# First mixer of a graph network: sums taken two tiles later, attention results formed in rows

## The edit

In the first block the chunk copy goes and the loops are written out tile by tile. TensorE adds the sums of tile t-2 after the key-value product and query piece of tile t; value tiles carry a column of ones for each half, so each sum has 129 columns instead of 257. The zeros are bfloat16. In the second block the queries are the stationary operand and the context with four key-sum columns (132 columns) the moving one, so results and their 8 normalisers come out in rows; TensorE turns them, ScalarE copies them out of PSUM and TensorE projects them, two and four tiles behind. GpSimd adds the bias. Names of new semaphores are left out of the diff.

```diff
 with ExitStack() as mix:
...
-context = mix.enter_context(nc.sbuf_tensor("context", [128, 2, 128], F32))
-key_sums = mix.enter_context(nc.sbuf_tensor("key_sums", [128, 2, 128], F32))
+context = mix.enter_context(nc.sbuf_tensor("context", [128, 2, 128 + 4], F32))
 with ExitStack() as phase, nc.Block() as block:
     def s(name, shape, dt=F32):
...
-    vx = s("vx", [P, TG, C + 1])
-    zeros = s("zeros0", [P, 512])
+    vx = s("vx", [P, TG, 2, 129])
+    zeros = s("zeros0", [P, 129], BF16)
...
+    Q_PIECES = [(g * NG + first, n, m) for g in range(G) for first, n in HALVES for m in range(2)]
+    q_after = {t: [4 * (t // TG) + t % TG] if t % TG < 4 else [] for t in range(T)}
...
     @block.tensor
     def _(pe):
...
+        def add_sums(t):
+            pe.wait_ge(kx_ready, t + 1)
+            for c in range(2):
+                last = nc.tensor.matmul(ps[:, 6 + c, 0:129], kx[:, t % TG, c * 128:(c + 1) * 128],
+                                        vx[:, t % TG, c, :], start=False, stop=True, skip_group_check=True)
+            last.then_inc(sums_done, 1)
-            pe.wait_ge(chunk_in, g + 1)
         pe.wait_ge(masked, 7)
         for c in range(2):
+            nc.tensor.matmul(ps[:, 6 + c, 0:129], zeros[:, 0:128], zeros[:], start=True, stop=True,
+                             skip_group_check=True)
+        pe.wait_ge(landed, 32)
+        for t in range(T):
+            if t >= 4:
+                pe.wait_ge(kx_ready, t - 3)
+            for c in range(2):
+                last = nc.tensor.matmul(ps[0:P, 2 + t % 4, :], xnT[:, c, t * P:(t + 1) * P], wkv[:, c, :],
+                                        start=(c == 0), stop=(c == 1))
+            last.then_inc(kv_done, 1)
+            for piece in q_after[t]:
+                first, n, m = Q_PIECES[piece]
+                if piece >= 2:
+                    pe.wait_ge(q_out, piece - 1)
-                pe.wait_ge(kv_out, g * TG + (j + TG + 1))
                 for c in range(2):
+                    last = nc.tensor.matmul(ps[:, piece % 2, 0:n], wq[:, c, m * 128:(m + 1) * 128],
+                                            xnT[:, c, first:first + n], start=(c == 0), stop=(c == 1))
+                last.then_inc(q_done, 1)
+            if t >= 2:
+                add_sums(t - 2)
+        add_sums(T - 2)
+        add_sums(T - 1)
...
     @block.scalar
     def _(act):
...
+        act.wait_ge(masked, 7)
+        for t in range(T):
+            j = t % TG
+            act.wait_ge(kv_done, t + 1)
+            nc.scalar.activation(kneg[:, j, :], ps[0:P, 2 + t % 4, 0:C], ACT.Relu,
+                                 scale=-1.0).then_inc(k_neg_out, 1)
+            nc.scalar.activation(vx[:, j, :, 0:128],
+                                 ps[0:P, 2 + t % 4, C:2 * C].rearrange("p (a n) -> p a n", a=2),
+                                 ACT.Copy).then_inc(kv_out, 1)
+            act.wait_ge(k_neg_out, t + 1)
+            nc.scalar.activation(kex[:, j, :], kneg[:, j, :], ACT.Exp, scale=-1.0).then_inc(kv_out, 1)
+            for piece in q_after[t]:
+                n = Q_PIECES[piece][1]
+                act.wait_ge(q_done, piece + 1)
+                nc.scalar.activation(neg[:, piece % 4, 0:n], ps[:, piece % 2, 0:n], ACT.Relu,
+                                     scale=-1.0).then_inc(q_neg_out, 1)
+                act.wait_ge(q_neg_out, piece + 1)
+                nc.scalar.activation(ex[:, piece % 4, 0:n], neg[:, piece % 4, 0:n], ACT.Exp,
+                                     scale=-1.0).then_inc(q_exp_out, 1)
...
     @block.vector
     def _(dve):
...
-            nc.vector.tensor_copy(xc[:], xnT[:, :, ds(g * NG, NG)]).then_inc(chunk_in, 1)
...
+        for t in range(T):
+            j = t % TG
+            dve.wait_ge(kv_out, 2 * t + 2)
+            nc.vector.scalar_tensor_tensor(kx[:, j, :], ps[0:P, 2 + t % 4, 0:C], 0.0, kex[:, j, :],
+                                           ALU.max, ALU.add).then_inc(kx_ready, 1)
+            for piece in q_after[t]:
+                first, n, m = Q_PIECES[piece]
+                dve.wait_ge(q_exp_out, piece + 1)
+                nc.vector.scalar_tensor_tensor(qT[:, m, first:first + n], ps[:, piece % 2, 0:n], 0.0,
+                                               ex[:, piece % 4, 0:n], ALU.max, ALU.add).then_inc(q_out, 1)
+        dve.wait_ge(sums_done, T)
         dve.wait_ge(masked, 7)
+        heads = block_mask[:].rearrange("p (h d) -> p h d", h=4)[:, :, 0]
         for c in range(2):
+            nc.vector.tensor_tensor(context[:, c, 0:128], ps[:, 6 + c, 0:128], block_mask[:], ALU.mult)
+            nc.vector.tensor_scalar(context[:, c, 128:132], heads, ps[:, 6 + c, 128:129], None, ALU.mult)
...
 with ExitStack() as phase, nc.Block() as block:
...
-    rden = s("rden0", [128, 4, 313])
...
+    den = s("den0", [P, TG, 2, 4])
+    att = s("att_rows0", [P, TG, C])
+    attT = s("att_cols0", [128, TG, 2, P])
...
+    @block.gpsimd
+    def _(pool):
+        pool.wait_ge(landed, 32)
+        for g in range(G):
+            x_g = xres[:, g * TG:(g + 1) * TG, :]
+            nc.gpsimd.tensor_tensor(x_g, x_g, bproj[:].unsqueeze(1).to_broadcast([P, TG, C]),
+                                    ALU.add).then_inc(biased, 1)
     @block.tensor
     def _(pe):
...
+        for i in range(T + 4):
+            if i < T:
+                if i >= 2:
+                    pe.wait_ge(att_rows, i - 1)
                 for m in range(2):
+                    last = nc.tensor.matmul(ps[0:P, i % 2, m * 132:(m + 1) * 132],
+                                            qT[:, m, i * P:(i + 1) * P], context[:, m, :],
+                                            start=True, stop=True)
+                last.then_inc(att_done, 1)
+            t = i - 2
+            if 0 <= t < T:
+                pe.wait_ge(att_rows, t + 1)
+                if t >= 2:
+                    pe.wait_ge(attT_out, t - 1)
                 for c in range(2):
+                    last = nc.tensor.transpose(ps[:, 2 + t % 2, c * P:(c + 1) * P],
+                                               att[:, t % TG, c * 128:(c + 1) * 128], ident[0:P, 0:P])
+                last.then_inc(turned, 1)
+            t = i - 4
+            if t >= 0:
+                if t == 0:
+                    pe.wait_ge(landed, 32)
+                pe.wait_ge(attT_out, t + 1)
+                if t >= 4:
+                    pe.wait_ge(rows_out, t - 3)
+                for c in range(2):
+                    last = nc.tensor.matmul(ps[0:P, 4 + t % 4, 0:C], attT[:, t % TG, c, :], wproj[:, c, :],
                                             start=(c == 0), stop=(c == 1))
                 last.then_inc(rows_done, 1)
+    @block.scalar
+    def _(act):
+        for t in range(T):
+            act.wait_ge(turned, t + 1)
+            if t >= TG:
+                act.wait_ge(rows_done, t - TG + 1)
+            nc.scalar.activation(attT[:, t % TG, :, :].rearrange("p c n -> p (c n)"),
+                                 ps[:, 2 + t % 2, 0:2 * P], ACT.Copy).then_inc(attT_out, 1)
...
     @block.vector
     def _(dve):
...
-            nc.vector.tensor_tensor(x_g, x_g, bproj[:].unsqueeze(1).to_broadcast([P, TG, C]),
...
+        for i in range(T + 6):
+            if i < T:
+                j = i % TG
+                dve.wait_ge(att_done, i + 1)
+                if i >= TG:
+                    dve.wait_ge(turned, i - TG + 1)
+                sums = ps[0:P, i % 2, 0:2 * 132].rearrange("p (a n) -> p a n", a=2)
+                step(nc.vector.tensor_scalar(den[:, j, :, :], sums[:, :, 128:132], 1e-6, None, ALU.max))
+                step(nc.vector.reciprocal(den[:, j, :, :], den[:, j, :, :]))
+                nc.vector.tensor_tensor(att[:, j, :].rearrange("p (a h d) -> p a h d", a=2, h=4),
+                                        sums[:, :, 0:128].rearrange("p a (h d) -> p a h d", h=4),
+                                        den[:, j, :, :].unsqueeze(3).to_broadcast([P, 2, 4, DH]),
+                                        ALU.mult).then_inc(att_rows, 1)
+            t = i - 5
+            if 0 <= t < T:
+                dve.wait_ge(biased, t // TG + 1)
                 dve.wait_ge(rows_done, t + 1)
+                nc.vector.tensor_tensor(xres[:, t, :], ps[0:P, 4 + t % 4, 0:C], xres[:, t, :],
+                                        ALU.add).then_inc(rows_out, 1)
+            t = i - 6
+            if t >= 0:
+                dve.wait_ge(rows_out, t + 1)
+                nc.vector.bn_stats(norm_stats[:, t, :], xres[:, t, :])
...
```

More of the change, by code:

```diff
@@ L1576, in graph_kernel @@
                     wkv = s("wkv0", [128, 2, 2 * C])
-                    xc = s("xc0", [128, 2, NG])
                     neg = s("q_neg", [128, 4, 313])
@@ L1582, in graph_kernel @@
                     kx = s("kx", [P, TG, C])
-                    vx = s("vx", [P, TG, C + 1])
-                    zeros = s("zeros0", [P, 512])
+                    vx = s("vx", [P, TG, 2, 129])
+                    zeros = s("zeros0", [P, 129], BF16)
```

(84 more changed lines are left out.)

## The computation

```python
q = jnp.einsum('bnc,oc->bno', x, Wq).reshape(B, N, h, d).transpose(0, 2, 1, 3)
kv = jnp.einsum('bnc,oc->bno', x, Wkv).reshape(B, N, 2, h, d)
k = kv[:, :, 0].transpose(0, 2, 1, 3)
v = kv[:, :, 1].transpose(0, 2, 1, 3)
q = jax.nn.elu(q) + 1.0
k = jax.nn.elu(k) + 1.0
k_sum = k.sum(axis=2)
D_inv = 1.0 / jnp.maximum(jnp.einsum('bhnd,bhd->bhn', q, k_sum), 1e-06)
context = jnp.einsum('bhnd,bhne->bhde', k, v)
attn = jnp.einsum('bhnd,bhde->bhne', q, context) * D_inv[..., None]
out = attn.transpose(0, 2, 1, 3).reshape(B, N, C)
out = jnp.einsum('bnc,oc->bno', out, Wproj) + bproj
```

## Where the time went without the edit

| what | value |
|---|---|
| time, median of three | 4952.27 us |
| the profiled execution | 4961.38 us, span 4959.6 us |
| mean granted TensorE clock | 0.871 of full speed |
| TensorE, VectorE, ScalarE, GpSimd busy | 77%, 47%, 29%, 12% of the span |
| both blocks of the mixer, from its first instruction to the first of the next normalisation | 1933.2 to 2202.6 us |
| mean of one: key features (`kx`), VectorE | 424 ns, 25 times |
| mean of one: residual add of a tile (`xres`), VectorE | 424 ns, 25 times |
| mean of one: statistics of a tile, VectorE | 412 ns, 25 times |

### Profiler output for the unedited kernel

One profiled execution on the slowest core, in us unless ns is written; L12 is line 12 of the kernel. 1 busy time (PEld: TensorE's weight loads), 2 busy tenths in 40 slices (PEclk: granted clock), 3 DMA queues, 4 the chain that ended last, 5 costly groups with the idle time before them and its releaser, 6 DMA issues. The chain is left out here.

```text
span 4959.6 us, 87750 instructions
## 1 busy us (share of the span) xinstructions
PE 3796.2 (77%) x23290; PEld 2673.2 (54%) x23291; DVE 2312.1 (47%) x5702; ACT 1415.0 (29%) x3088; POOL 605.9 (12%) x666
## 2 busy tenths in 40 slices
PE   5888764999698898664373629749989788789999
PEld 2444433666487597342263416539879344357776
DVE  8988878888400311262073420260220666543333
ACT  3566732777400101200010103230000124223333
POOL 1000000000000000004514460200000455200000
PEclk9999965878798999965596859869999899889999
DMA  2111220222342152002110111214334100010000
GB/s 101 49 71 71 90 68 25 86 88 72 110 178 95 40 196 95 3 9 50 13 48 5 37 26 39 92 70 169 146 117 181 33 1 1 4 22 13 13 13 26
DMA packets 128984, 317.98 MB, mean 64 GB/s; under 512 B 46782, under 2 KB 80045, under 8 KB 114376
## 3 DMA queue, kind: packets, MB, share of 16 engines
q1 hardware_dynamic: 113664, 300.41, 17.3%
q0 software_dynamic: 11808, 9.68, 1.4%
q10 hardware_dynamic: 3404, 6.53, 0.3%
HBM read 244.26 MB, written 72.46 MB: 64 GB/s over the span
## 5 line engine op out<-in xcount | busy, mean ns | idle before, releaser
L538 PE MATMUL ps<-hot_key,hot_src 128*126 128x512 bf16 (+1 forms) x2208 | 432.1, 314 | 39.9 <-DVE hot_key L503 10.6
L503 DVE TENSOR_SCALAR hot_key<-col_iota,edge_key,neg_group 128x625 bf16<-128x625 int16 x1104 | 461.2, 440 | 0.0
L2412 PE MATMUL ps<-xnT,ew 128*128 (+2 forms) x640 | 209.4, 484 | 205.3 <-issue 129.8
L1322 PE MATMUL ps<-gnn_u_thirds,near 125*128 125x256 bf16 x3000 | 335.9, 275 | 23.1 <-issue 23.1
L538 PEld LDWEIGHTS ps<-hot_key,hot_src 128*126 128x126 bf16 x2208 | 213.6, 136 | 249.8 <-DVE hot_key L503 169.8
L1322 PEld LDWEIGHTS ps<-gnn_u_thirds,near 125*128 125x128 bf16 x3000 | 330.4, 141 | 26.9 <-issue 24.8
L2412 PEld LDWEIGHTS ps<-xnT,ew 128*128 128x128 f32 x640 | 132.6, 213 | 276.2 <-issue 160.6
L2287 POOL DMA_INDIRECT rows_room<-node_table,src_idx x256 | 260.2, 1017 | 142.6 <-issue 142.6
L501 DVE TENSOR_SCALAR hot_src<-col_iota,src_low 128x125 bf16<-128x125 int16 x828 | 211.2, 255 | 58.5 <-PE ps L538 48.0
L2446 PE MATMUL ps<-table_thirds,rows_room 125*128 125x144 bf16 x1728 | 130.7, 234 | 117.1 <-issue 81.2
L850 PE MATMUL ps<-row_hot,slot_hot 128*128 128x512 f16 x1088 | 217.6, 351 | 3.1 <-DVE row_hot L1063 2.6
(11 more groups left out here) (564 smaller groups left out, 6745.5 us busy)
## 6 DMA issues: line engine op xcount, KB each, us to landing
near<-adjacency SPq DMA_DIRECT2D x80, 1562.5 KB, 6.5
adjacency<-counts SPq DMA_DIRECT2D x125, 312.5 KB
own_in<-own_rows SPq DMA_DIRECT2D x34, 512.0 KB, 3.8
expert_rows<-rows_y SPq DMA_DIRECT2D x75, 125.0 KB
rows_room<-expert_rows SPq DMA_DIRECT2D x25, 375.0 KB
pair_in<-high_rows SPq DMA_DIRECT2D x34, 256.0 KB, 4.6
pair_in<-low_rows SPq DMA_DIRECT2D x34, 256.0 KB, 5.2
agg0a_adj<-adjacency SPq DMA_DIRECT2D x5, 1562.5 KB, 9.4
```

The lines of the kernel that those rows point to most:

```text
L503: nc.vector.tensor_scalar(hot_key[:, j, :], col_iota[:], edge_key[:, ds(chunk, 1)], neg_group[:, ds(group, 1)], ALU.subtract, ALU.is_equal ...
L538: last = nc.tensor.matmul(sums[:, b:e], hot_src[:, j, :], hot_key[:, j, b:e], start=False, stop=True, skip_group_check=True)
L1322: last = nc.tensor.matmul(ps[:, j, 0:width], lead_tiles[BUF[j]][:, k, :], parts.thirds[:, k, i, :], start=(k == 0 and i == 0), stop=(k == ...
L2412: last = nc.tensor.matmul(ps[:, piece % 2, 0:n], w1[i][:, c, m * 128:(m + 1) * 128], xnT[:, c, ds(g * NG + first, n)], start=(c == 0), sto ...
```

## Expected

Both blocks were taken to wait on latency or VectorE before, and to be paced by TensorE after. Savings of 58 and 50 us make 108, less 5: 4952 - 103 = 4849 us, range 4815 to 4890.

## On the chip

New time over old: 0.9717, so faster.

The changed kernel takes 4816.99 us (median of 8 runs, 4811.4 to 4819.37) against 4956.13 us (4943.58 to 4968.86, 8 runs). The ratio is 0.9717, with a 95% interval of 0.9704 to 0.9729. That is 139.1 us, or 2.8%, less. It lies inside the forecast range, near its lower end.

A forecast was written before the change was run, and what follows sets the result against it.

The forecast's parts named there:

- About 1.5 us of return latency hides behind other products: First block: with sums two tiles behind, the features' return, a 1.51 us TensorE idle per tile before, is hidden.
- TensorE's work should set the pace: First block: key-value 44 us, queries 23, sums 19, together 86; with 8 for loads and ends about 94 instead of 152.
- sums fall to their weight loads, 0.73 us a tile: First block: sums with 129 columns take only as long as their weight loads, 19 us in all.
- 2.2 to 2.5 us: Second block, TensorE per tile: four weight-load-bound records 0.75 us, two turning 0.4, four projecting 0.25 to 0.32 each; 60 us for 25.
- Fill and drain: Second block: added to TensorE's 60 us for 25 tiles, making 68 us against about 118 before.
- Below TensorE: Second block: VectorE, without wide reciprocals, takes 1.9 us a tile, 48 us, less than TensorE's 60 us.
- Less 5 for POOL's bias adding late and for unhidden issue: Both blocks: 5 us taken off the 108 us saving for GpSimd's late bias add and issue time not hidden.
- short records would keep the clock at its lower level: Rival, both blocks: weight loads and products take nearly twice as long, some 75 us more, ending near 4925 us.
- each written-out tile step would stall 2.5 us at issue: Strongest way to slower: cold issue in all 50 tile steps plus the lower clock, say 5,000 us; slower given 0.02.

## Looking back

### Why the prediction was right in direction and too small in size

**The main cause.** The mixer's two blocks went from 269.4 to 130.8 us, the whole of the measured gain, mainly because TensorE hardly waits in them any more: its idle time there fell from 100 to 11 us, its busy time from 169 to 120 us. Two parts carry most of it. Putting the sums back behind their own tile's key-value product alone lengthened the first block from 85.2 to 131.8 us: 46.6 us of waiting for the key features to return. Widening only the normalisers again, from 8 to 256 columns, lengthened the second block from 45.6 to 86.1 us: 40.5 us. Narrowing only them in the old kernel shortened its second block from 116.6 to 66.8 us. Part of this came through the clock: with TensorE's work unchanged its busy time fell from 67 to 47 us, as the granted clock rose from 0.71 to 0.94.

**The rest of the sum, as far as it was isolated.** Sums of 129 instead of 257 columns gave 9.8 us, the bias on GpSimd 2.3 us. Of the first block's 67.6 us this leaves 11.2 us for the missing chunk copy and the spreading of the query pieces. They weren't run alone. The old timeline fits them: in four of the five chunks TensorE waited 1.19 us for the copy and 0.2 to 0.6 us between the query pieces, and in two of these chunks query pieces ran partly at the low clock (0.69 and 0.61 granted), as here with 12 records in 5.40 us where 8 took 2.37.

```profile
1998.14 5.40 PE L1631 MATMUL ps<-xc,wq 128*128 128x313 f32 x12 [1.19 <-DVE xc L1678]
```

Of the second block's 71.0 us about 19 us are left (71.0 - 49.8 - 2.3) for the interleaved order of TensorE's jobs and the earlier start. The start alone is read from the traces: TensorE began 4.4 us after the context was ready, waiting for the bias's load, and now 0.3 us. How the other 15 us divide was not run.

**"About 1.5 us of return latency hides behind other products": right.** With the sums back behind their own tile the wait of 1.51 us is there again in every tile; the changed kernel has it in none.

**"TensorE's work should set the pace", 94 us for the first block: right; 85.2 measured.** Key-value product and query piece were sized well, 1.72 us for 1.75 and 1.06 us for 1.2. The failing term is "sums fall to their weight loads, 0.73 us a tile": measured 0.44 us, 7 us less over 25 tiles. The 0.73 us was the length of a row of four weight loads beside products of 257 columns. With 129 columns the records follow each other by 0.11 us, while each load is still listed with 0.19 us: the loads overlap. There is a floor, but a lower one: with sums of 65 columns a tile took as long as with 129, 3.22 us. The page "TensorE: Matmul & The Clock Gate" of the Trainium skill, section "LDWEIGHTS (loading the stationary operand)", gives a load's time as its columns divided by 1.2 in ns, an estimate of 107 ns for 128 columns. By that rule four loads take 0.43 us; the trace agrees with 0.44 us from start to start, and the listed lengths of 0.19 us do not.

**"2.2 to 2.5 us" of TensorE a tile in the second block, 68 us in all: the step that failed most.** The block took 45.6 us. A tile measured 1.54 us, some 21 us less than the 60 us forecast for 25 tiles. The same mistake with weight loads gave 0.75 us for the results (0.45 measured) and 0.4 us for turning (0.22). The projection's records, priced from a stretch at the low clock as 0.25 to 0.32 us each, took 0.22 us, at a granted clock of 0.96 over the block and 1.00 in its steady part. What kept the clock at 0.71 before stays open. Waits by themselves don't explain it: with the normalisers wide again in the new form TensorE waited in nearly every tile and was busy in only 53 of the 75 us from 2030 us on, and was granted 0.96 there. Fill and drain, forecast with 8 us, took about 7, a stop of 1.9 us included.

**"Below TensorE", VectorE at 1.9 us a tile: right in order, 1.43 us in size,** and off the path. The two levels lie so close that a bias of 0.30 us a tile on VectorE is already felt.

**"Less 5 for POOL's bias adding late and for unhidden issue": right in kind, 1.9 us in size.** VectorE waited 3.8 us for GpSimd's first bias add. That held up the division of the next tile, and TensorE, which waits for it, stopped: 3.46 us from results to results for 1.53. VectorE caught up afterwards, at 1.43 us a tile against 1.54; TensorE, which sets the pace, could not. The same stop ends at the same time, 12.6 to 12.7 us into the block, in the three other kernels with this second block, and all four take 45.6 to 45.7 us. An earlier first bias add would thus be the next gain, by an estimate from these rows up to 1.9 us; it was not run. GpSimd began it 8.4 us into the block, 3.2 us after TensorE's first projection, which had waited for the same loads; what held it no run shows.

**The rivals.** One was that short records would keep the clock at its lower level, 75 us dearer. They didn't: it was 0.94 and 0.96 of full speed in the two blocks, near the 2.4 GHz level. (The price was too low by its own words: nearly twice the time for 86 and 60 us of work is well over 100 us more.) The other was that each written-out tile step would stall 2.5 us at issue. None did: TensorE's rows in the steady stretch have no idle time from issue.

The forecast of 103 us and the measured 139 differ by 9 us in the first block, 22 us in the second and the 5 us of allowance, whose 1.9 us are already in the second block's 45.6. That the result still fell inside the range, 2 us above its lower end, is owed to the width of the range: all three misses went the same way.

### What to carry to other kernels

Price short matmuls by the spacing of their starts in a stretch where they follow one another, not by the listed length of a weight load or of the row; the overlap is most of the difference. When an accumulation waits for other engines to return its operand, move it a tile or two behind: the wait (here 1.5 us in each of 25 tiles) goes as a whole. A quantity that is equal over a head's features should be inverted once per head, in the layout in which it is narrow, and the turning this costs (here 0.22 us of TensorE a tile) is cheap beside a reciprocal of 2.12 us.

### What the runs showed of the hardware that wasn't expected

- A float32 record with its own weight load of 128 columns has a floor of about 0.11 us at high clock. 129 columns and 65 columns gave the same period of 3.22 us, 257 columns 3.64 us.
- VectorE's reciprocal costs about 6.25 ns a column: 1.75 us for 256 and 0.20 us for 8, so (1.75 - 0.20) / 248. The 2.12 us for 313 columns fit it. An addition of 256 columns took 0.42 us in all.
- Taking VectorE's work out of TensorE's waits raised TensorE's clock as well, from 0.71 to 0.94 in the old second block with narrow normalisers, before anything of TensorE's own work was changed. Its 20 projection records went from 6.41 to 4.58 us.
- GpSimd adds 125x1280 in 2.89 us (mean) where VectorE takes 1.48 us. Off the path this doubled cost was still the better place, by 2.3 us (one run), although its first add came late.
- In five kernels GpSimd began its first bias add 8.4 to 8.6 us into the block. In two of them TensorE's first projection, behind a wait for the same loads, had begun 4.4 us into it, so GpSimd came at least 4 us after the loads had landed.
